# Regrouping the tiles of a routed feed-forward layer and reordering its tail

**Profiler page.** One profiled execution on the slowest core, in us unless ns is written; L12 is line 12 of the kernel. 1 busy time (PEld: TensorE's weight loads), 2 busy tenths in 40 slices (PEclk: granted clock), 3 DMA queues, 4 the chain that ended last, 5 costly groups with the idle time before them and its releaser, 6 DMA issues.

```text
span 701.3 us, 35723 instructions
## 1 busy us (share of the span) xinstructions
PE 685.8 (98%) x13868; PEld 643.3 (92%) x13868; DVE 535.9 (76%) x3226; ACT 427.4 (61%) x2678; POOL 121.2 (17%) x209
## 2 busy tenths in 40 slices
PE   7999999999999999999999999999999999998896
PEld 5899999999999999999999999999999999997795
DVE  4777777777787777887888788878877878877455
ACT  4555555555766666567666665766667666664342
POOL 4011111111101111112121112121212122211202
PEclk9999999999999999999999999999999999999998
DMA  8915000604431100054221001633110353333411
GB/s 303 364 72 207 7 7 7 243 10 156 165 123 60 43 15 11 14 207 168 97 93 56 22 19 49 240 127 111 55 63 15 127 176 105 101 105 129 131 47 51
DMA packets 45659, 71.97 MB, mean 103 GB/s; under 512 B 6157, under 2 KB 28499, under 8 KB 45363
## 3 DMA queue, kind: packets, MB, share of 16 engines
q1 hardware_dynamic: 41490, 64.38, 26.1%
q0 software_dynamic: 1984, 4.07, 2.1%
q10 hardware_dynamic: 2016, 1.25, 0.6%
HBM read 14.31 MB, written 21.04 MB: 50 GB/s over the span
## 4 chain that ended last, share of the span: by engine, by line
PE 95%; DMA 1%; DVE 1%; SPq 1%; issue 1%; ACT 0%; POOLq 0%; DVEq 0%
PE rs_bank L1220 34%; PE nz_bank L1220 24%; PE hid_bank_b L1220 12%; PE work L1220 11%; PE y_bank L1220 8%; PE hid_bank_a L1220 7%; DMA out<-o_sb 1%; DMA yg<-rows,pos 0%; SPq L623 0%; DMA rows<-y_sb 0%; DVE fin_g L1196 0%; DVE hid_b L1176 0%; SPq L599 0%; SPq L598 0%; SPq L602 0%
## 5 line engine op out<-in xcount | busy, mean ns | idle before, releaser
L1220 PE MATMUL nz_bank<-h_ring,wg 128*64 128x16 f32 x4088 | 207.2, 211 | 0.0
L1220 PE MATMUL rs_bank<-s_ring,ws_sb 128*64 128x128 f32 x1024 | 195.1, 272 | 0.0
L795 ACT ACTIVATE r_fac<-rs_bank 128x8 f32<-128x8 f32 x512 | 91.6, 179 | 168.7 <-PE rs_bank L1220 161.6
L1220 PEld LDWEIGHTS nz_bank<-h_ring,wg 128*64 128x64 f32 x4088 | 160.7, 136 | 1.6
L1220 PE MATMUL rs_bank<-mw,wg 128*64 128x8 f32 x2044 | 146.7, 202 | 0.0
L1220 PE MATMUL rs_bank<-u,wg 128*64 128x8 f32 x2044 | 140.3, 206 | 0.0
L1220 PEld LDWEIGHTS rs_bank<-s_ring,ws_sb 128*64 128x64 f32 x1024 | 127.2, 136 | 9.1
L1101 DVE TENSOR_TENSOR_SCAN nz_bank<-r_fac,nz_bank 128x16 f32<-128x16 f32 x512 | 99.7, 195 | 46.2 <-ACT r_fac L795 30.4
L1105 DVE SCALAR_TENSOR_TENSOR mw<-v_fac,h_ring 128x8 f32<-128x8 f32 x512 | 85.6, 167 | 57.8
L1220 PEld LDWEIGHTS rs_bank<-mw,wg 128*64 128x64 f32 x2044 | 103.2, 135 | 18.9 <-DVE mw L1105 4.9
L801 ACT ACTIVATE v_fac<-nz_bank 128x8 f32<-128x8 f32 x512 | 91.1, 178 | 42.3
(11 more groups left out here) (181 smaller groups left out, 1129.1 us busy)
## 6 DMA issues: line engine op xcount, KB each, us to landing
wx<-w_all SPq DMA_DIRECT2D x58, 578.0 KB, 3.5
rows<-zeros SPq DMA_DIRECT2D x3, 4096.0 KB, 14.5
rows<-y_sb SPq DMA_DIRECT2D x66, 64.0 KB, 1.8
w_all<-in_w SPq DMA_DIRECT2D x2, 2048.0 KB, 15.4
xs_sb<-rows SPq DMA_DIRECT2D x54, 64.0 KB, 3.0
x_sb<-in_x SPq DMA_DIRECT2D x1, 1920.0 KB, 8.8
out<-o_sb SPq DMA_DIRECT2D x19, 64.0 KB, 2.5
out<-o_sb ACTq DMA_DIRECT2D x13, 64.0 KB, 1.5
```

What stands on the lines that cost most here:

```text
L795: nc.scalar.activation(r_fac[:, k, :, 1], r_cols(q, t), ACT.Tanh, scale=0.5).then_inc(rn_ready, 1)
L1220: last = nc.tensor.matmul(out[c:c + COLS], weights[:, c:c + COLS], moving, start=start, stop=stop, skip_group_check=skip_group_check)
```

**Old kernel.**

| what | value |
|---|---|
| median of 3 runs (lowest, highest) | 701.41 us (700.33, 702.38) |
| the profiled execution's own time | 703.28 us |
| its span in the profile | 701.3 us |
| granted clock of TensorE, mean | 0.995 |
| busy: TensorE matmul, weight load | 685.8 us (98%), 643.3 us (92%) |
| busy: VectorE, ScalarE, GpSimd | 535.9 us (76%), 427.4 us (61%), 121.2 us (17%) |
| chain that ended last: TensorE | 95% of the span |

**Task.**

```python
h = _layernorm(x) * (1 + ca) + sa
# scan over the 512 tokens: h_ssm = silu(h_ssm @ A.T + bxt); GRU with gates r, z, n
x = x + ga * scan(h)
h = _layernorm(x) * (1 + cb) + sb
gate_probs = softmax(h @ gate_w.T); expert_idx = argmax(gate_probs)
for e in range(8):
    ye = relu(h @ w1[e] + b1[e]) @ w2[e] + b2[e]      # 128 -> 512 -> 128
    out = out + where(expert_idx == e, ye * expert_w, 0)
x = x + gb * out
```

**Change tried.** The groups of tiles get the sizes 6, 6, 6, 6, 7, so that the first four have 52 slots in place of 54 and the last has 14 in place of 12. Dense experts 0 and 1 are placed ahead of the last group's slots, from step 522 on, two more stand between its slots, and four follow. The last group's dispatch tables are made from step 525 on in place of step 513. The dense results leave PSUM (the accumulation into `acc`) at steps of their own and lie in other columns, gathered tiles of the fourth group are finished no earlier than step 530, transposed rows of the tail go through the bank `work`, and there are four output buffers in place of two.

```diff
...
-SIZE = [6, 7, 7, 6, 5]
+SIZE = [6, 6, 6, 6, 7]
+DENSE_FIRST = 2
 NG = len(SIZE)
 FIRST = [sum(SIZE[:k]) for k in range(NG)]
 GMAX = max(SIZE)
...
-ORDER = [("slot", n) for n in range(SLOT0[NG - 1])]
+ORDER = [("slot", n) for n in range(SLOT0[NG - 1])] + [("expert", e) for e in range(DENSE_FIRST)]
 for i in range(SIZE[-1] + E - 1):
     ORDER.append(("slot", SLOT0[NG - 1] + i))
-    if i % 4 == 3 and i // 4 < 2:
-        ORDER.append(("expert", i // 4))
+    if i % 5 == 4 and i // 5 < 2:
+        ORDER.append(("expert", DENSE_FIRST + i // 5))
 ORDER += [("expert", e) for e in range(sum(what == "expert" for what, _ in ORDER), E)]
 SLOT_OF = {i: n for i, (what, n) in enumerate(ORDER) if what == "slot"}
 EXPERT_OF = {i: n for i, (what, n) in enumerate(ORDER) if what == "expert"}
...
 NBUF = 7
 ND = 4
 RING = 12
+NO = 4
 W_EXP = 2 * FC * P + FC + P
 ENDED = (2, 2, 0, 0, 0, 0, 0, 0, 0, 1, 1, 0, 0, 0, 1, 0)
...
     return max(k for k in range(NG) if SLOT0[k] <= n)
+DENSE_AT = NT * T + 10
+
+
 def last_tile(k):
     return FIRST[k] + SIZE[k] - 1
...
 def dispatch_at(k, n):
     at = (last_tile(k) + 2) * T
-    return at + (2 + n if at < NT * T else 1 + n // 3)
+    return at + (2 + n if at < NT * T else 13 + n // 2)
 def scatter_at(j):
...
 def order_of_units(k):
     first, end = SLOT0[k], SLOT0[k + 1] if k < NG - 1 else len(ORDER)
-    todo = [("X", first, 0)]
+    todo = [("X", first, 0)] if first in SLOT_OF else []
     for n in range(first, end):
         todo += [("A", n, 0), ("A", n, 1)]
         if n > first:
...
     u, used = NT * T, 0
     for k in range(NG):
-        if rows_at(k) + 4 > u:
+        if k < NG - 1 and rows_at(k) + 4 > u:
             u, used = rows_at(k) + 4, 0
+        if k == NG - 1 and DENSE_AT > u:
+            u, used = DENSE_AT, 0
         for i, what in enumerate(order_of_units(k)):
             if what in ready:
                 continue
-            if i == 1:
+            if i == 1 and what[1] in SLOT_OF:
                 u, used = u + 1, 0
             while used >= room(u):
                 u, used = u + 1, 0
             at.setdefault(u, []).append(what)
             used += 1
+            if k < NG - 1 and what[0] in "AC" and what[2]:
+                on_act.add(what)
     return at, on_act, relu_open
...
 Y_STEP = {SLOT_OF[i]: u for u, what in UNITS.items() for kind, i, second in what
           if kind == "B" and second and i in SLOT_OF}
 Y_AT = {u: n for n, u in Y_STEP.items()}
+ACC_AT = {max(u, (NT + 1) * T + E + 2 * EXPERT_OF[i]): EXPERT_OF[i] for u, what in UNITS.items() for kind, i, second in what
+          if kind == "B" and second and i in EXPERT_OF}
 def final_steps():
...
             if u >= NT * T:
                 u = max(u, gather[FIRST[k] + i - 1] + (9 if k < NG - 1 else 3), NT * T + 13)
             gather[FIRST[k] + i] = u
-            f = max(f + 1, u + (4 if u < NT * T else 12))
+            f = max(f + 1, u + (4 if u < NT * T else 12), NT * T + 18 if u + 4 >= NT * T else 0)
             final[FIRST[k] + i] = f
     return gather, final
...
 GATHER_AT, FINAL_AT = final_steps()
 OUT_AT = {j: u + (0 if u + 2 > NT * T else 2 if u % T == 2 else 1) for j, u in FINAL_AT.items()}
 TAIL = NT * T + 1
-TAIL_X = TAIL + 1
+TAIL_X = NT * T + 12
 X_STEP = {SLOT_OF[i]: u for u, what in UNITS.items() for kind, i, second in what if kind == "X"}
 U_END = max(max(FINAL_AT.values()), max(UNITS)) + 4
...
         y_sb = sb("y_sb", [P, NBUF, P])
         yg = sb("yg", [P, 4, P])
         fin_g = sb("fin_g", [P, P])
-        o_sb = sb("o_sb", [P, 2, P])
+        o_sb = sb("o_sb", [P, NO, P])
         gate = sb("gate", [P, E])
         acc = sb("acc", [P, P])
...
         gate_ready, acc_step = sem("gate_ready"), sem("acc_step")
         w2_done, y_ready, fin_step, o_ready, stored = (
             sem("w2_done"), sem("y_ready"), sem("fin_step"), sem("o_ready"),
-            [sem("stored0"), sem("stored1")])
+            [sem(f"stored{b}") for b in range(NO)])
         def ge(eng, s, n):
...
         def rows_bank(n):
-            return hid_bank[0][:, P:2 * P] if X_STEP[n] < TAIL_X else rs_bank[0][:, 0:P]
+            return hid_bank[0][:, P:2 * P] if X_STEP[n] < TAIL_X else work[:, 0:P]
         def bias1(i, chunk):
...
         def dense_y(e):
-            return (nz_bank[0], nz_bank[1], rs_bank[0], rs_bank[1])[e % ND][:, 0:P]
+            return (nz_bank[0], nz_bank[1], rs_bank[0], rs_bank[1])[e % ND][:, P:2 * P]
         mod_sa, mod_ca, mod_ga, mod_sb, mod_cb, mod_gb = (mod[:, k * P:(k + 1) * P] for k in range(6))
         ident = const_sb[:, C_ID:C_ID + P]
...
                 for j in range(NS):
                     if u == OUT_AT[j] + 3 and OUT_AT[j] < TAIL:
                         ge(eng, o_ready, j + 1)
-                        eng.dma_start(out[:, j * P:(j + 1) * P], o_sb[:, j % 2, :]).then_inc(stored[j % 2], 16)
+                        eng.dma_start(out[:, j * P:(j + 1) * P], o_sb[:, j % NO, :]).then_inc(stored[j % NO], 16)
             steps(step)
-            for q in range(2):
-                eng.wait_ge(stored[q], 16 * NT // 2)
+            for q in range(NO):
+                eng.wait_ge(stored[q], 16 * NT // NO)
         @block.gpsimd
...
             def store_out(j):
                 ge(eng, o_ready, j + 1)
-                eng.dma_start(out[:, j * P:(j + 1) * P], o_sb[:, j % 2, :]).then_inc(stored[j % 2], 16)
+                eng.dma_start(out[:, j * P:(j + 1) * P], o_sb[:, j % NO, :]).then_inc(stored[j % NO], 16)
             eng.wait_ge(seed_step, SEED_STEPS)
             eng.wait_ge(bank_filled, 3)
...
                         ge(eng, w1b_ready, 2 * i + h + 1)
                         nc.vector.tensor_scalar(hid_b[:, h, :], hid_bank[1][:, 0:P], bias1(i, 2 * h + 1), 0.0,
                                                 ALU.add, ALU.max).then_inc(relu_b_ready, 1)
-                    if second and kind == "B" and i in EXPERT_OF:
-                        e = EXPERT_OF[i]
-                        ge(eng, w2_done, 2 * i + 2)
-                        ge(eng, acc_step, E + e)
-                        nc.vector.scalar_tensor_tensor(out=acc[:, :], in0=dense_y(e), scalar=gate[:, e:e + 1],
-                                                       in1=acc[:, :], op0=ALU.mult, op1=ALU.add).then_inc(acc_step, 1)
                     if second and kind == "B" and i in SLOT_OF:
                         n = SLOT_OF[i]
                         ge(eng, w2_done, 2 * i + 2)
...
                                 else w_all[:, fixed_expert(n), 2 * FC * P + FC:W_EXP])
                         nc.vector.tensor_tensor(y_sb[:, n % NBUF, :], y_bank[:, 0:P], b2_n,
                                                 ALU.add).then_inc(y_ready, 1)
+                if g in ACC_AT:
+                    e = ACC_AT[g]
+                    ge(eng, w2_done, 2 * ORDER.index(("expert", e)) + 2)
+                    ge(eng, acc_step, E + e)
+                    nc.vector.scalar_tensor_tensor(out=acc[:, :], in0=dense_y(e), scalar=gate[:, e:e + 1],
+                                                   in1=acc[:, :], op0=ALU.mult, op1=ALU.add).then_inc(acc_step, 1)
                 for j in range(NS):
                     if g == FINAL_AT[j]:
                         eng.wait_ge(yg_loaded[j % 4], 16 * (j // 4 + 1))
...
                                                        in1=mod_gb, op0=ALU.mult, op1=ALU.mult).then_inc(fin_step, 1)
                     if g == OUT_AT[j]:
                         ge(eng, fin_step, j + 1)
-                        ge(eng, stored[j % 2], 16 * (j // 2))
-                        nc.vector.tensor_tensor(o_sb[:, j % 2, :], fin_g[:, :], x_sb[:, j * P:(j + 1) * P],
+                        ge(eng, stored[j % NO], 16 * (j // NO))
+                        nc.vector.tensor_tensor(o_sb[:, j % NO, :], fin_g[:, :], x_sb[:, j * P:(j + 1) * P],
                                                 ALU.add).then_inc(o_ready, 1)
             steps(step)
...
             ge(eng, o_ready, j)
             nc.vector.tensor_tensor(fin_g[:, :], acc[:, :], mod_gb, ALU.mult).then_inc(fin_step, 1)
             ge(eng, fin_step, j + 1)
-            ge(eng, stored[j % 2], 16 * (j // 2))
-            nc.vector.tensor_tensor(o_sb[:, j % 2, :], fin_g[:, :], x_sb[:, j * P:(j + 1) * P],
+            ge(eng, stored[j % NO], 16 * (j // NO))
+            nc.vector.tensor_tensor(o_sb[:, j % NO, :], fin_g[:, :], x_sb[:, j * P:(j + 1) * P],
                                     ALU.add).then_inc(o_ready, 1)
...
                     if X_STEP[n] < TAIL_X:
                         ge(eng, relu_a_ready, 2 * i)
                     else:
-                        ge(eng, h_ready, NT * T)
+                        ge(eng, ld_ready, NT)
                     transpose(rows_bank(n), xs_sb[:, b, :] if n < FIXED0 else xs_last[:, n - FIXED0, :]).then_inc(x_filled, 1)
                     return
                 if kind in "AC":
...
                         ge(eng, h2T_ready, j + 1)
```

(4 more changed lines are left out.)

**Outcome.** The kernel needs nearly the same time, 0.30% less.

The changed kernel takes 701.02 us (median of 20 runs, 700.22 to 705.29), and the kernel before, measured beside it, 703.19 us (20 runs, 700.33 to 705.68). The ratio is 0.9970 with a 95% interval of 0.9957 to 0.9982: some 2.1 us faster, where 4.9 us were forecast (696.5 us against the 701.41 us known then). The profiled execution took 700.89 us with a span of 699.0 us; before it was 703.28 us with a span of 701.3 us.

What follows compares the result with a forecast made beforehand. TensorE was taken to bound the tail until 678, then the gathers: seven to 690.2, the last landing 1.6 us later, two tiles finished in 1.3, a store of 2.3, about 695.5; plus 1 us for stalls, 696.5 us, range 692.0 to 701.0.

Steps and rivals of the forecast that it cites:

- Hardly any spilled work: Fourth group's units left for after step 512: at least 43 (about 10 us) with the old sizes, nearly none with the new.
- Tile 31's input is ready at 641, because tables and gathered tiles no longer stand ahead of it on VectorE: Start of the new tail: tile 31's transposed input ready at 641, where it was 643.8, through less work ahead on VectorE.
- The stall behind a late gather and the lower clock go: TensorE in the tail: the 2.64 us stall behind a late gather and the clock of 0.82 after it should go.
- The forecast's case for a slower kernel: Tail: TensorE idles in steps 513 to 521, clock falls, a dozen units spill, gathers wait for four buffers; 703 us, chance 0.09.
- Four dense experts and fourteen slots take 37 us, to 678: TensorE's tail from tile 31's input at 641: two dense experts, fourteen slots, two more dense experts take 37 us, to 678.
- From there the end is no longer TensorE's, but the gathers': After 678: TensorE's four remaining dense experts end at 686, but the gathers set the end, about 695.5.
- The gathers' term: End of the tail: seven gathers at 0.94 + 0.30 us each run from 681.5 to 690.2.
- The waits for output buffers are gone with four of them: End of the tail: the waits of 1.54 us for an output buffer are gone with four buffers.
- stalls not seen: Allowance of 1 us added to the chain's end for unseen stalls.

**Why the prediction was wrong.**

The direction was right and the size was not: 4.9 us less were forecast (696.5 us), some 2.1 us less were measured (701.02 us, ratio 0.9970), just outside the range that ended at 701.0 us. The "tail" below is the time from the end of the recurrence to the end of the kernel in a trace.

**The main cause of the outcome.** The kernel is faster because the new group sizes free TensorE's tail of 26 units of work (218 to 192), and by no more than some 2.1 us because the slots start late and two more gathers stand behind them. The last slot's result comes 3.4 us sooner behind the end of the recurrence (47.74 against 51.16 us). With the sizes put back it came at 51.87 us: the order alone makes it 0.7 us later, with two more dense experts ahead of it, and the sizes 4.1 us sooner. Two things stand between that and the end. The last group has seven tiles to gather in place of five, at 1.26 us each. And the fifth gather waits for a buffer that the first finished tile frees, and this tile stands behind TensorE's last dense expert. So the end follows TensorE's end by 10.6 us in the changed kernel, and by 8.0 us with the order of the tail changed and the sizes put back. Of the 4.1 us by which the sizes bring TensorE's end and the gathers' start forward, two more gathers took 2.5 us. The tail was 66.9 us with the sizes put back, 65.4 us with both changed, and 68.3 us before: the sizes brought 1.5 us and the order 1.4 us. The two times agree with this split (ratios 0.9985 and 0.9970), but their intervals overlap; it rests on the traces.

**"Hardly any spilled work" was right.** At least 43 units of the first four groups were forecast behind the recurrence with the old sizes, and there were 46, now 2.

**"Tile 31's input is ready at 641, because tables and gathered tiles no longer stand ahead of it on VectorE" had the right time for a wrong reason.** The transposed input was written by 640.73, where it was 643.84. But with the same order of the tail and the sizes put back it came 10.97 us behind the recurrence, against 10.57 us before and 6.82 us in the changed kernel: VectorE was done 1.7 us ahead of the transposition, and TensorE was still in the fourth group's units. The sizes moved it, not the order on VectorE. That 641 was met is in part luck.

**"The stall behind a late gather and the lower clock go" was right.** TensorE was busy for 5.00 of 5 us between 660 and 665 at a granted clock of 1.00, where it had been 3.10 us at 0.82. The forecast's case for a slower kernel, that the clock falls while TensorE has no slots ahead of tile 31, did not come: the clock was 1.00 between 635 and 640, where TensorE was busy for 4.44 us, 3.65 us of it with matmuls that do nothing else (its `hold_clock`). That these kept the clock up is not shown, since no run leaves them out.

**"Four dense experts and fourteen slots take 37 us, to 678" was the step that failed.** From tile 31's input to the last slot's result it took 40.9 us. That result started at 681.4, 3.4 us late, and of these 3.0 us were there at the first result: 9.46 us behind the input, where two dense experts and one slot from 641 on make 6.4 us. From the first result to the last it was 31.46 us, and thirteen slots at 2.1 us with two dense experts at 1.9 us make 31.1 us. The pace was right and the start was not. Of the 3.0 us, 1.5 us are VectorE's: right behind the input it has tile 31's softmax, the dispatch tables and eight sums in one queue with TensorE's relus. With tables and sums moved to later steps, the first result came at 7.98 us. Another 0.7 us are, by an estimate of three units at 0.23 us, the order of the units: a slot's last two stand behind three of the next slot, which can be read in the program and was left out. The softmax stayed where it was, and the rest, some 0.8 us, was not taken apart. The Trainium skill (Perfetto Trace Analysis, "Tensor Engine Instruction (MATMUL, LD_WEIGHTS)") calls VectorE a strict FIFO. The trace agrees: the relu that TensorE waits for starts at 646.05, behind `passed` at 645.92, though the matmuls that it reads had ended by 644.65, while TensorE is idle for 1.03 us.

**"From there the end is no longer TensorE's, but the gathers'" failed as well.** The forecast let TensorE end at 686 without a consequence. It ended at 688.4, and the first finished tile, on which the fifth gather waits, came right behind it. With the sums moved, with two output buffers, and with the sums moved and fourteen result buffers, the tail ended 10.6 us behind the last dense expert's result, as in the changed kernel. Only with seven gather buffers did the chain leave TensorE's last experts out (9.7 us), and with tables and sums both moved, where the last slot's store took 2.98 us to land.

**A cost that was not in the forecast, SyncE's queue.** Even where VectorE is relieved, the end does not move: with the sums moved alone the last result was at 41.12 us behind the input, against 40.92 us. Six weight loads at 2.8 us stand ahead of the first store of a slot's result, and a result waits for a buffer (0.95 us). With fourteen result buffers in place of seven as well, the last result came at 40.42 us. With tables and sums both moved, 1.7 us were gained up to the eleventh result; then TensorE waited 1.24 us for the rows of a slot, and the twelfth result 1.75 us for a store, both issued late in that queue, and the last result was at 40.73 us. So the start on VectorE and the queue on SyncE hold the last slot at nearly the same time.

**The gathers' term was mis-sized by 0.8 us.** Seven gathers were put at 8.7 us, and took 9.5 us from 684.16 to 693.65, since the fifth waited 1.27 us for a finished tile. The four buffers had been named, but only in the case for a slower kernel. With seven buffers the tail was 64.6 us in place of 65.4 us. The last gather's instruction ended at 693.65, and its data were used at 695.31. The Trainium skill (DMA: Bandwidth & Descriptors, "Anatomy of one DMA — SWDGE (gpsimd) path") gives about 2.0 us of fixed cost for a transfer issued by GpSimd. The trace, with 1.66 us from the end of the instruction and 2.61 us from its start, has it in between.

**"The waits for output buffers are gone with four of them" was right in effect and wrong in cause.** From the last gather's start to the last output tile it went from 5.52 to 3.72 us. But with two output buffers in the changed kernel the tail was the same 65.4 us, so the new order and sizes do without them. That it was the later steps of the finishing is argued from the program, not shown.

**The level.** The chain was added up in times of the trace and given as a time of the kernel. The trace's span is 1.9 to 2.0 us shorter than the time of the same execution (699.0 and 700.89 us, 701.3 and 703.28 us). Beside the span of 699.0 us the chain's 696.5 us is 2.5 us low. The gathers started 2.7 us later than put (684.16 against 681.5): the last slot was 3.4 us late, and 0.7 us more had been allowed between its result and the gathers than they took. They took 0.8 us longer, and 1 us had been added for stalls not seen.

**What to carry to other kernels.**

When work is taken out of a tail, follow the chain past the engine that had the work: here TensorE was done at 688.4, and the kernel at 699.0. What counts there is the last result, its store, a row of gathers and the last output's store, and the first consumer of the row, if it stands in its engine's program behind the old work. Where a last group is made larger, count what grows with it behind the last matmul, and count the ring of buffers with the start of the first consumer. And before moving work off a crowded engine, look for the queue that stands right behind it: here a relief of 1.5 us on VectorE was down to 0.2 us at the last slot's result, behind the weight loads on SyncE, and nothing of it reached the end.

**What the runs showed of the hardware.**

In the changed kernel and the two runs that differ from it only behind the recurrence, the recurrence ended at 633.64, 632.19 and 632.49 us, and in the three runs that differ in a number of buffers at 631.95, 633.78 and 634.11 us. The mean granted clock was 0.994 to 0.996, and the distance from there to tile 31's transposed input was 6.82 us in all six. The spread of these six, 2.2 us, is as large as the change's whole effect, and a tail is better compared from a landmark than from the start of the span. Where in the recurrence the difference arises was not looked for.

The loads of an expert's weights and a slot's rows, with two indices read from memory, followed each other on SyncE every 2.8 to 2.9 us in the changed kernel (649.26, 652.08, 654.94, 657.87, 660.68, 663.52), though the instruction that issues the weights is 0.50 us. SyncE's rows in the chain of the run with the sums moved:

```profile
652.50 0.21 SPq L610
652.71 0.04 issue
652.75 0.16 SPq L610
...
653.11 0.50 SPq L611
653.61 0.04 issue
653.65 0.27 SPq L614
...
654.35 0.65 SPq L616
```

These rows span 2.5 us: the reading of two indices (L610, L614), the issue of the weights (L611) and of the slot's rows (L616), and short instructions between them. The next load begins at 655.05.
